# Tiny operations of a distance stage: one input moved from SBUF to PSUM

## The chip, the cores and the metric

One core of a Trainium2 chip runs the whole kernel. The metric is the device time of one execution in microseconds. The kernel before has a median of 861.8 us in 3 runs (858.34 to 862.65).

## The reference

32 batches of tokens `x` (256 tokens of 256 values) attend to 77 context rows each, not by a softmax but by dynamic time warping: the Euclidean distances of all pairs, a cumulative cost, and the path through it, along which context rows are added to the tokens. After that a mixture of experts with one expert for each token follows.

```python
def _pairwise_euclidean(a, b):
    aa = jnp.sum(a * a, axis=-1)[:, None]
    bb = jnp.sum(b * b, axis=-1)[None, :]
    ab = a @ b.T
    return jnp.sqrt(jnp.maximum(aa + bb - 2.0 * ab, 0.0))
...
row0 = jnp.cumsum(D[0])
r = d_ij + jnp.minimum(jnp.minimum(up, left), diag)      # every later cell of the cost
...
expanded = jnp.zeros((T_large, d)).at[j_idx].add(small[i_idx] * valid)
...
x = x + _L0_xattn_ref(ctx_1024, _layernorm(x, axis=-1))
x = x + _L0_ffn_ref(_layernorm(x, axis=-1), Wr, br, ln_g, ln_b, W1, b1, W2, b2)
```

`_layernorm` subtracts the mean and divides by sqrt(variance + 1e-5). The expert part takes the expert with the largest router logit, two products with a ReLU between, and a gate.

## The kernel before, in words

The kernel runs in stages: distances (0 to 147 us), the cost table of the time warping (from 161 us), the walk back along the path, the moving of context rows with the router and a sort of the tokens by expert, and the expert products (from 412 us). While the table is built, ScalarE and TensorE split the expert weights into halves of two precisions.

The change touches the distance stage alone. It treats one batch in a step. Every engine has its own instruction stream, written out by `pipeline`: a list of pairs (lag, function), so that in step s a function with lag k handles batch s - k, in the order of the list. The x rows have four buffers (`AR`); SyncE's `reload_x` issues the load of batch b + 4 once VectorE has normalised batch b (`xn_ready`), then `reload_c` and `store_dist` follow on the same queue. ScalarE's queue issues 1 MB of expert weights every fourth batch (`load_w1`).

VectorE's step, in its order: `invert` (L752, one over the deviation, 128x2), `square_dist` (L815, reads the distances from a bank), `newton_product` (L756), `moments` (L746), `newton_square` (L761), `inverse_root` (L821, a first guess of one over a root, 77x256), `newton_apply` (L766, the refined one over the deviation, times -2, in `rstd_2`), `statistics` (L740, two of them, which wait for the x load), `normalise` (L807, two of them), `norm_square` (L773), `norm` (L779, the norm of each token, `xx`). L756, L761, L766, L773 and L779 work on 128x2 elements, 8 bytes in each partition, and all their operands lie in SBUF (`w_mem` in the rows). L786 and L790, in the first step alone, read sums of the router weights from bank 7.

TensorE's step: `turn_logits` (L1216), `products` (L1200 the distances, L1204 the norms added to them, L1208 the context logits, 77x8), `turn` (L1182 and L1188, transposes of the context rows and of the normalised tokens). ScalarE's step: `deviations` (L554, waits for L746), `keep_rows` (L575 and L576, reads what the products left), `take_root` (L589), `keep_logits`, `squares`, `square_root` (L594), `read_turned` (L567 and L569). GpSimd's step: three operations on 77x256 elements in SBUF, L482, L485 and L493, which finish the distances; L482 waits for L594. Each engine counts its results in semaphores, on which the others wait.

Batches alternate between two sets of PSUM banks by parity u: 0 and 1, 2 and 3, 4 and 5, and 6 and 7 for the context logits, of which 8 columns are used.

Of the kernel before, what the change touches and what calls it, by code (L numbers as in the profile page):

```python
# [24 lines left out]
ACT = mybir.ActivationFunctionType  # L25
# [3 lines left out]
B, S, T, D = 32, 256, 77, 256  # L29
E, F = 8, 1024  # L30
W0 = 96
TW = W0 + E
NTOK = B * S
KD = D // P
KF = F // P
EPS = 1e-5
# [3 lines left out]
AR = 4  # L40
AT = S // P
# [29 lines left out]
def after(eng, sem, count):  # L71

    if not (isinstance(count, int) and count <= 0):
        eng.wait_ge(sem, count)


def pipeline(eng, count, per, stages, peel=1):

    def step(i, q):
        for lag, stage in stages:
            back = (q - lag) // per
            if isinstance(i, int) and not 0 <= i * per + q - lag < count:
                continue
            stage(i + back if back else i, (q - lag) % per)

    full = count // per
    for s in range(peel * per):
        step(s // per, s % per)  # L90
    if full > peel + 1:
        with eng.Fori(peel, full - 1) as i:
            for q in range(per):
                step(i, q)
    for s in range(max(full - 1, peel) * per, count + max(lag for lag, _ in stages)):
        step(s // per, s % per)
# [21 lines left out]
def build(nc, x, ctx, w_router, b_router, ln_g, ln_b, w1, b1, w2, b2, out):  # L118
# [4 lines left out]
    with ExitStack() as stack:  # L123
        def sb(name, shape, dt=F32):
            return stack.enter_context(nc.sbuf_tensor(name, shape, dt))
# [6 lines left out]
        bank = [stack.enter_context(nc.psum_tensor(f"bank{n}", [P, 512], F32)) for n in range(8)]  # L132
        ident = sb("ident", [P, P])
        tri = sb("tri", [P, P], BF16)
        ones_h = sb("ones_h", [P, P], BF16)
        ones_f = sb("ones_f", [P, P])
# [12 lines left out]
        N_SMALL = E * KF + 2 * KD  # L149
        small_in = sb("small_in", [N_SMALL, P])  # L150
        small_t = sb("small_t", [P, N_SMALL])
        wr = sb("wr", [P, KD, E])
# [21 lines left out]
        c_logits = sb("c_logits", [P, B, E])  # L174
# [27 lines left out]
        area = Area(w2_mem)  # L202
# [4 lines left out]
        c_t = area(2, KD, TW)  # L207
# [8 lines left out]
        stats = area(AR, AT, 6)  # L216
        mv = area(B, AT, 2)
        dev = area(AR, AT)
        rstd = area(AR, AT)
        rstd_2 = area(B, AT)  # L220
        newton = area(AR, AT)
        xx = area(4, AT)
        cc = area(4, 1, parts=T)

        area = Area(w2_mem)
# [4 lines left out]
        area = Area(work)  # L230
# [8 lines left out]
        area = Area(work)  # L239
# [10 lines left out]
        area = Area(work)  # L250
# [19 lines left out]
        sig = Signals()  # L270
# [269 lines left out]
        def _(act):  # L540
            sc = nc.scalar
# [29 lines left out]
            def keep_rows(i, q):  # L571
                b, u = i * AR + q, q % 2
                after(act, sig["x_logits_done"], b - 3)
                act.wait_ge(sig["dist_done"], b + 1)
                sc.activation(l_rows[:, q, :], bank[4 + u][W0:TW, 0:S], ACT.Copy).then_inc(sig["l_rows_ready"], 1)  # L575
                sc.activation(c_logits[0:T, bass.ds(b, 1), :].rearrange("p b e -> p (b e)"), bank[6 + u][0:T, 0:E], ACT.Copy)\  # L576
                    .then_inc(sig["c_logits_kept"], 1)

            def keep_logits(i, q):
# [11 lines left out]
            def square_root(i, q):  # L591
                b, r = i * AR + q, q % 4
                act.wait_ge(sig["root_ready"], b + 1)
                sc.activation(root2[:, r, :], root[:, r, :], ACT.Square).then_inc(sig["root2_ready"], 1)  # L594

            pipeline(act, B, AR, [(1, deviations), (4, keep_rows), (6, take_root), (6, keep_logits), (2, squares), (6, square_root), (2, read_turned), (0, load_w1)], peel=B // AR)


            def weight_squares(n, name, e, junk):
                mem, _, at, _, column_n = places(ORDER.index((name, e)))  # L600
                after(act, sig[f"{name}_squared"], n)
                sc.activation(junk, mem[:, at:at + WSLOT], ACT.Square, accum_out=ssq[:, column_n:column_n + 1]).then_inc(sig[f"{name}_squared"], 1)
# [12 lines left out]
            def low(n):  # L615

                _, mem_h, _, to, _ = places(n)
                for j in range(CHUNKS):
                    m = CHUNKS * n + j
                    act.wait_ge(sig["lo_made"], m + 1)  # L620
                    sc.activation(mem_h[:, to + WSLOT + j * 512:to + WSLOT + (j + 1) * 512], LOW[j][:, :], ACT.Copy)\  # L621
                        .then_inc(sig["lo_kept"], 1)
# [105 lines left out]
        def _(dve):  # L728
            ve = nc.vector
# [33 lines left out]
            def newton_apply(i, q):  # L763

                dve.wait_ge(sig["newton_chain"], (i * AR + q) * 3 + 3)
                ve.scalar_tensor_tensor(out=rstd_2[:, i * AR + q, :], in0=newton[:, q, :], scalar=-3.0, in1=rstd[:, q, :], op0=ALU.add, op1=ALU.mult)\  # L766
                    .then_inc(sig["rstd_ready"], 1)

            def norm_square(i, q):
                b = i * AR + q  # L770
                after(dve, sig["dist_done"], b - 3)
                dve.wait_ge(sig["rstd_ready"], b + 1)
                ve.tensor_tensor(xx[:, q, :], rstd_2[:, b, :], rstd_2[:, b, :], ALU.mult).then_inc(sig["xx_squared"], 1)  # L773

            def norm(i, q):

                b = i * AR + q
                dve.wait_ge(sig["xx_squared"], b + 1)
                ve.tensor_scalar(xx[:, q, :], xx[:, q, :], -0.25 * D * EPS, float(D), ALU.mult, ALU.add).then_inc(sig["xx_ready"], 1)  # L779

            def centre_router(i, q):

                if isinstance(i, int) and i * AR + q == 0:
                    dve.wait_ge(sig["a_cleared"], 4)
                    dve.wait_ge(sig["small_t_done"], 1)
                    ve.tensor_copy(small_t[:, :], bank[7][:, 384:384 + N_SMALL]).then_inc(sig["small_kept"], 1)  # L786
                    dve.wait_ge(sig["wr_sum_done"], 1)
                    for u in range(2):
                        for c in range(KD):
                            ve.scalar_tensor_tensor(out=c_t[:, u, c, W0:TW], in0=bank[7][:, 0:E], scalar=-1.0 / D, in1=wr[:, c, :],  # L790
                                                    op0=ALU.mult, op1=ALU.add).then_inc(sig["wr_centred"], 1)

            def small_terms(i, q):
# [24 lines left out]
            def inverse_root(i, q):  # L818
# [3 lines left out]
                    .then_inc(sig["rsq_ready"], 1)  # L822

            pipeline(dve, B, AR, [(2, invert), (5, square_dist), (2, newton_product), (1, moments), (2, newton_square),
                                  (5, inverse_root), (2, newton_apply), (0, statistics),
                                  (2, normalise), (2, norm_square), (2, centre_router), (2, small_terms), (2, norm)], peel=B // AR)
            link(ve.scalar_tensor_tensor(out=spread[:, :], in0=mv.rearrange("p b t m -> p (b t) m")[:, :, 1], scalar=EPS, in1=rstd_2.rearrange("p b t -> p (b t)"),
                                         op0=ALU.add, op1=ALU.mult))
# [336 lines left out]
        def _(pe):  # L1165
            te = nc.tensor
            pe.wait_ge(sig["ones_made"], 1)
            pe.wait_ge(sig["small_loaded"], 16 * 5)
            for c in range(KD):
                last = te.matmul(bank[7][:, 0:E], ones_f[:, :], wr[:, c, :], start=(c == 0), stop=(c == KD - 1))  # L1170
            last.then_inc(sig["wr_sum_done"], 1)
            pe.wait_ge(sig["ident_made"], 1)

            te.transpose(bank[7][:, 384:384 + N_SMALL], small_in[:, :], ident[0:N_SMALL, 0:N_SMALL]).then_inc(sig["small_t_done"], 1)

            def turn(i, q):
                b, u = i * AR + q, q % 2
# [13 lines left out]
            def products(i, q):  # L1191
                b, u = i * AR + q, q % 2
                after(pe, sig["d2_ready"], b - 1)
                after(pe, sig["c_logits_kept"], b - 1)
                if isinstance(b, int) and b == 0:
                    pe.wait_ge(sig["wr_centred"], 2 * KD)
                pe.wait_ge(sig["ct_read"], b + 1)
                pe.wait_ge(sig["xt_read"], b + 1)
                for c in range(KD):
                    te.matmul(bank[4 + u][0:TW, 0:S], c_t[:, u, c, :], x_t[:, u, c, :], start=(c == 0), stop=(c == KD - 1))  # L1200

                pe.wait_ge(sig["xx_ready"], b + 1)
                for t in range(AT):
                    te.matmul(bank[4 + u][0:T, t * P:(t + 1) * P], xx[:, q, t:t + 1].to_broadcast([P, T]), ident[:, :], start=False, stop=True,  # L1204
                              skip_group_check=True)

                for c in range(KD):
                    last = te.matmul(bank[6 + u][0:T, 0:E], c_t[:, u, c, 0:T], c_t[:, u, c, W0:TW], start=(c == 0), stop=(c == KD - 1))  # L1208
                last.then_inc(sig["dist_done"], 1)

            def turn_logits(i, q):
# [5 lines left out]
                last.then_inc(sig["x_logits_done"], 1)  # L1217

            pipeline(pe, B, AR, [(6, turn_logits), (3, products), (2, turn)], peel=B // AR)


# [156 lines left out]
```

## Time and profile before

| | |
|---|---|
| median of 3 runs | 861.8 us |
| the profiled execution | 862.98 us |
| its span | 861.1 us |
| VectorE busy | 634.8 us, 74% of the span |
| TensorE busy | 668.5 us, 78% |
| ScalarE busy | 428.7 us, 50% |
| GpSimd busy | 279.0 us, 32% |

All rows come from one profiled execution; the 1.9 us between its span and its time lie outside of the instructions. DVE is VectorE, ACT ScalarE, POOL GpSimd, PE TensorE's products, SPq and ACTq the instructions of SyncE and ScalarE that issue DMAs. An instruction counts as busy from its start to its end, also while the hardware holds it up. In a timeline a row is the start, the duration, the engine, line, operation, output and inputs, and how many were merged.

### The profile page before, as it was taken

Reading aid. Unit: us, or ns where it says so; the run is one execution under the profiler, and the core shown is the slowest. Engines: PE = TensorE matmul, PEld = TensorE weight load, DVE = VectorE, ACT = ScalarE, POOL = GpSimd, SP = SyncE. Lnnn points to the kernel's source line nnn. Section 1 sums busy time; section 2 is a strip of 40 time slices with the busy share of each in tenths; the row PEclk is TensorE's granted clock in tenths of the full one; section 3 lists DMA queues with packets and bytes.
Section 4 is the critical chain, followed back from the end, with each engine's and each line's share of the span. In section 5 each row is a group of like instructions: output and inputs, shape, how many; then the busy total and the mean of one; then the engine's idle time right before and its main releaser. Section 6 shows DMA issues by size and latency. Waiting matters only on the chain.

```text
span 861.1 us, 18396 instructions
## 1 busy us (share of the span) xinstructions
PE 668.5 (78%) x5073; PEld 549.0 (64%) x5074; DVE 634.8 (74%) x1880; ACT 428.7 (50%) x929; POOL 279.0 (32%) x429
## 2 busy tenths in 40 slices
PE   4777665008885578750599999999999999999993
PEld 3655554003332267640489998998988999899983
DVE  5999875499998869993467777777777777777762
ACT  2777654756877535430344444444444444444440
POOL 4556543256630005777002222222222221222211
PEclk9999986558998776665699999999999999999997
DMA  4656773641041063786301111111111111111000
GB/s 159 196 158 213 179 156 47 178 140 17 15 115 32 0 210 97 247 266 204 89 27 31 51 51 50 49 49 47 46 31 45 49 49 50 51 51 51 29 10 1
DMA packets 74262, 76.08 MB, mean 88 GB/s; under 512 B 25896, under 2 KB 67821, under 8 KB 73966
## 3 DMA queue, kind: packets, MB, share of 16 engines
q1 hardware_dynamic: 64374, 49.74, 21.4%
q0 software_dynamic: 6944, 17.01, 5.7%
q10 hardware_dynamic: 2880, 8.55, 3.2%
q8 instruction: 31, 0.51, 0.2%
q14 instruction: 33, 0.27, 0.1%
HBM read 52.16 MB, written 23.22 MB: 88 GB/s over the span
## 4 chain that ended last, share of the span: by engine, by line
PE 53%; DVE 23%; POOL 9%; issue 6%; DMA 6%; SPq 1%; ACT 1%; DVEq 0%; POOLq 0%; ACTq 0%
PE bank L1317 8%; PE bank L1318 8%; PE bank L1319 8%; PE bank L1336 8%; PE bank L1335 8%; PE bank L1334 8%; POOL sorted_rows L523 7%; DVE work L951 4%; DVE work L875 3%; DMA w_mem<-in_x 3%; POOL work L506 2%; DVE w_mem L807 2%; PE bank L1301 2%; DVE w_mem L740 1%; DMA work<-w_mem 1%
## 5 line engine op out<-in xcount | busy, mean ns | idle before, releaser
L720 ACT ACTIVATE work<-bank,b_s,relu_scale 128x256 f32<-128x256 f32 x312 | 159.0, 559 | 203.0 <-PE bank L1319 198.5
L532 POOL DMA_INDIRECT out<-work x78 | 86.2, 1105 | 356.3 <-DVE work L1157 335.6
L1317 PE MATMUL bank<-work,w_mem 128*128 128x256 f16 x624 | 171.2, 274 | 1.1 <-DVE work L1130 1.1
L1319 PE MATMUL bank<-work,w_mem 128*128 128x256 f16 x624 | 171.1, 274 | 0.0
L1318 PE MATMUL bank<-work,w_mem 128*128 128x256 f16 x624 | 171.1, 274 | 0.0
L1334 PE MATMUL bank<-w_mem 128*128 x624 | 170.1, 273 | 0.0
L1336 PE MATMUL bank<-w_mem 128*128 x624 | 170.1, 273 | 0.0
L1335 PE MATMUL bank<-w_mem 128*128 x624 | 170.1, 273 | 0.0
L1140 DVE CAST w_mem<-work 128x512 f16<-128x512 f32 x156 | 66.3, 425 | 117.4 <-ACT work L720 116.0
L1142 DVE TENSOR_TENSOR w_mem<-work,w_mem 128x512 f16<-128x512 f32 x156 | 108.0, 692 | 5.4
L1235 PE MATMUL bank<-w_mem,diag 128*128 128x512 f32 x128 | 69.9, 629 | 21.0 <-ACT w_mem L621 10.5
L523 POOL DMA_INDIRECT sorted_rows<-work x48 | 46.5, 969 | 79.6 <-DVE work L1067 65.6
L1317 PEld LDWEIGHTS bank<-work,w_mem 128*128 x624 | 61.4, 98 | 9.0 <-issue 1.5
L1319 PEld LDWEIGHTS bank<-work,w_mem 128*128 x624 | 61.4, 98 | 7.4
L1318 PEld LDWEIGHTS bank<-work,w_mem 128*128 x624 | 61.4, 98 | 7.3
L1335 PEld LDWEIGHTS bank<-w_mem 128*128 128x128 f16 x624 | 61.1, 98 | 7.1
L1334 PEld LDWEIGHTS bank<-w_mem 128*128 128x128 f16 x624 | 61.1, 98 | 7.1
L1336 PEld LDWEIGHTS bank<-w_mem 128*128 128x128 f16 x624 | 61.1, 98 | 7.0
L709 ACT ACTIVATE work<-bank,b_s,g_s 128x256 f32<-128x256 f32 x78 | 39.8, 560 | 49.9 <-PE bank L1301 49.9
L1263 PE MATMUL bank<-b_all,work 128*128 128x256 f32 x128 | 47.0, 536 | 11.3 <-DMA b_all<-in_ctx 5.2
L1235 PEld LDWEIGHTS bank<-w_mem,diag 128*128 128x128 f32 x128 | 24.2, 199 | 48.8 <-issue 41.5
L1200 PE MATMUL bank<-w_mem 128*104 128x256 f32 x128 | 38.3, 426 | 18.6 <-ACT w_mem L569 18.6
(215 smaller groups left out, 1236.9 us busy)
## 6 DMA issues: line engine op xcount, KB each, us to landing
work<-sorted_rows SPq DMA_DIRECT2D x39, 260.0 KB, 2.7
w_mem<-in_x SPq DMA_DIRECT2D x32, 256.0 KB, 3.2
w_mem<-in_L_ffn_W ACTq DMA_DIRECT2D x8, 1024.0 KB, 6.9
w_mem<-in_L_ffn_W SPq DMA_DIRECT2D x8, 1024.0 KB, 9.3
work<-in_x SPq DMA_DIRECT2D x6, 1024.0 KB, 7.1
w_mem<-in_ctx SPq DMA_DIRECT2D x32, 77.0 KB
b_all<-in_ctx SPq DMA_DIRECT2D x8, 308.0 KB
sorted_rows<-pad_rows SPq DMA_DIRECT2D x9, 260.0 KB, 3.5
```

Of the source, the lines that this page charges most:

```text
L523: gp.indirect_dma_start(sorted_dram, bass.IndirectOffsetOnAxis(ap=slot[:, g % SETS, t:t + 1], axis=0), rows[g % SETS][:, t, :], None).then ...
L532: gp.indirect_dma_start(out_rows, bass.IndirectOffsetOnAxis(ap=tile_in[:, q, t, C_ID:C_ID + 1].bitcast(I32), axis=0), y_o[:, q % OUTS, t, ...
L720: last = sc.activation(h_f[:, j, (c % 2) * TR:(c % 2 + 1) * TR], bank[1 + j][:, (c % 2) * TR:(c % 2 + 1) * TR], ACT.Relu, bias=b1_s[:, bas ...
L1140: ve.tensor_copy(hi, h_f[:, j, :]).then_inc(sig["h_hi_ready"], 1)
L1142: ve.tensor_tensor(lo, h_f[:, j, :], hi, ALU.subtract).then_inc(sig["hs_ready"], 1)
L1235: te.matmul(LOW[j][:, :], diag[:, n % 2, :], mem_f[:, at + j * 512:at + (j + 1) * 512], start=True, stop=False)
L1317: te.matmul(to, hi, x_hi[:, u, d, :], start=(d == 0), stop=False)
L1318: te.matmul(to, hi, x_lo[:, u, d, :], start=False, stop=False)
L1319: last = te.matmul(to, lo, x_hi[:, u, d, :], start=False, stop=(d == KD - 1))
L1334: te.matmul(to, h_hi[:, u, c, ts], hi, start=(c == 0 and t == 0), stop=False)
L1335: te.matmul(to, h_hi[:, u, c, ts], lo, start=False, stop=False)
L1336: last = te.matmul(to, h_lo[:, u, c, ts], hi, start=False, stop=(c == KF - 1 and t == TT - 1))
```

## The change

`rstd` moves from SBUF into bank 7, and two new tiles lie beside it: `turned` and `turned_2`. `newton_apply` writes `turned` there. A new function `keep_rstd` copies it into `rstd_2` in SBUF; it stands in VectorE's list after `statistics` and before `normalise`. `norm_square` multiplies `turned` (PSUM) with `rstd_2` (SBUF) into `turned_2` (PSUM), and `norm` reads `turned_2` and writes `xx` in SBUF. The wait for `dist_done` moves from `norm_square` to `norm`.

As bank 7 is taken, the context logits of both parities share bank 6, 8 columns each, and the sums of the router weights move to bank 6. TensorE now waits ahead of the context logits of batch b, behind the other products, until ScalarE has read those of batch b - 1; before, it waited ahead of all products, for those of batch b - 2.

```diff
-        rstd = area(AR, AT)
+        rstd, turned, turned_2 = (bank[7][:, n * AR * AT:(n + 1) * AR * AT].rearrange("p (b t) -> p b t", b=AR) for n in range(3))
...
-                sc.activation(c_logits[0:T, bass.ds(b, 1), :]..., bank[6 + u][0:T, 0:E], ACT.Copy)\
+                sc.activation(c_logits[0:T, bass.ds(b, 1), :]..., bank[6][0:T, u * E:(u + 1) * E], ACT.Copy)\
...
             def newton_apply(i, q):
-                ve.scalar_tensor_tensor(out=rstd_2[:, i * AR + q, :], in0=newton[:, q, :], scalar=-3.0, in1=rstd[:, q, :], op0=ALU.add, op1=ALU.mult)\
-                    .then_inc(sig["rstd_ready"], 1)
+                ve.scalar_tensor_tensor(out=turned[:, q, :], in0=newton[:, q, :], scalar=-3.0, in1=rstd[:, q, :], op0=ALU.add, op1=ALU.mult)\
+                    .then_inc(sig["turned_ready"], 1)
+
+            def keep_rstd(i, q):
+                dve.wait_ge(sig["turned_ready"], i * AR + q + 1)
+                ve.tensor_copy(rstd_2[:, i * AR + q, :], turned[:, q, :]).then_inc(sig["rstd_ready"], 1)
 
             def norm_square(i, q):
                 b = i * AR + q
-                after(dve, sig["dist_done"], b - 3)
                 dve.wait_ge(sig["rstd_ready"], b + 1)
-                ve.tensor_tensor(xx[:, q, :], rstd_2[:, b, :], rstd_2[:, b, :], ALU.mult).then_inc(sig["xx_squared"], 1)
+                ve.tensor_tensor(turned_2[:, q, :], turned[:, q, :], rstd_2[:, b, :], ALU.mult).then_inc(sig["xx_squared"], 1)
 
             def norm(i, q):
+                after(dve, sig["dist_done"], b - 3)
                 dve.wait_ge(sig["xx_squared"], b + 1)
-                ve.tensor_scalar(xx[:, q, :], xx[:, q, :], -0.25 * D * EPS, float(D), ALU.mult, ALU.add).then_inc(sig["xx_ready"], 1)
+                ve.tensor_scalar(xx[:, q, :], turned_2[:, q, :], -0.25 * D * EPS, float(D), ALU.mult, ALU.add).then_inc(sig["xx_ready"], 1)
...
             pipeline(dve, B, AR, [(2, invert), (5, square_dist), (2, newton_product), (1, moments), (2, newton_square),
-                                  (5, inverse_root), (2, newton_apply), (0, statistics),
+                                  (5, inverse_root), (2, newton_apply), (0, statistics), (2, keep_rstd),
                                   (2, normalise), (2, norm_square), (2, centre_router), (2, small_terms), (2, norm)], peel=B // AR)
...
             def products(i, q):
                 after(pe, sig["d2_ready"], b - 1)
-                after(pe, sig["c_logits_kept"], b - 1)
...
+                after(pe, sig["c_logits_kept"], b)
                 for c in range(KD):
-                    last = te.matmul(bank[6 + u][0:T, 0:E], c_t[:, u, c, 0:T], c_t[:, u, c, W0:TW], start=(c == 0), stop=(c == KD - 1))
+                    last = te.matmul(bank[6][0:T, u * E:(u + 1) * E], c_t[:, u, c, 0:T], c_t[:, u, c, W0:TW], start=(c == 0), stop=(c == KD - 1))
                 last.then_inc(sig["dist_done"], 1)
```

## Rows read from the trace of the kernel before

**Rows 1.** Windows, 60 to 80 us: busy us by engine, clock, DMA share, GB/s

```profile
60.00:80.00 20.00, 14.56 (x106) 11.59 (x106) 19.83 (x73) 13.59 (x51) 12.17 (x17) 1.00 0.53 160
```

**Rows 2.** Groups by line, VectorE, 45 to 95 us: busy us, mean ns, idle before

```profile
L766 DVE SCALAR_TENSOR_TENSOR w_mem<-w_mem 128x2 f32<-128x2 f32 x13 | 8.3, 636 | 0.0
L779 DVE TENSOR_SCALAR w_mem<-w_mem 128x2 f32<-128x2 f32 x14 | 8.2, 588 | 0.5
L756 DVE SCALAR_TENSOR_TENSOR w_mem<-w_mem 128x2 f32<-128x2 f32 x13 | 6.1, 470 | 0.0
```

**Rows 3.** Timeline, VectorE and GpSimd in one step of mid-stage

```profile
60.60 0.74 POOL L485 TENSOR_TENSOR w_mem<-w_mem 77x256 f32<-77x256 f32 x1
60.86 0.50 DVE L756 SCALAR_TENSOR_TENSOR w_mem<-w_mem 128x2 f32<-128x2 f32 x1
...
61.48 0.28 DVE L821 TENSOR_SCALAR w_mem<-w_mem 77x256 int32<-77x256 int32 x1
61.48 0.86 POOL L493 TENSOR_TENSOR w_mem<-w_mem 77x256 f32<-77x256 f32 x1
...
61.69 0.68 DVE L766 SCALAR_TENSOR_TENSOR w_mem<-w_mem 128x2 f32<-128x2 f32 x1
...
63.60 0.73 POOL L482 TENSOR_TENSOR w_mem<-w_mem 77x256 f32<-77x256 f32 x1 [1.25 <-ACT w_mem L594]
...
63.77 0.58 DVE L779 TENSOR_SCALAR w_mem<-w_mem 128x2 f32<-128x2 f32 x1
```

**Rows 4.** Timeline, VectorE, a step in which GpSimd is idle

```profile
108.95 0.46 DVE L815 TENSOR_SCALAR w_mem<-bank,w_mem 77x256 f32<-77x256 f32 x1
109.33 0.15 DVE L756 SCALAR_TENSOR_TENSOR w_mem<-w_mem 128x2 f32<-128x2 f32 x1
...
109.87 0.74 DVE L740 BATCH_NORM_STATS2 w_mem<-w_mem 128x6 f32<-128x256 f32 x2
110.53 0.71 DVE L807 TENSOR_SCALAR w_mem<-w_mem 128x256 f32<-128x256 f32 x2
111.17 0.15 DVE L773 TENSOR_TENSOR w_mem<-w_mem 128x2 f32<-128x2 f32 x1
111.35 0.17 DVE L779 TENSOR_SCALAR w_mem<-w_mem 128x2 f32<-128x2 f32 x1
...
111.51 0.46 DVE L815 TENSOR_SCALAR w_mem<-bank,w_mem 77x256 f32<-77x256 f32 x1
```

**Rows 5.** Timeline, SyncE's queue, the x load issued at 29.31

```profile
29.31 0.37 SPq L306 DMA_DIRECT2D w_mem<-in_x  x1
```

**Rows 6.** Chain of waits, 95 to 160 us: start, us, what

```profile
98.47 7.85 DMA w_mem<-in_x
...
116.86 9.21 DMA w_mem<-in_x
...
150.89 10.01 DMA work<-w_mem
```

**Rows 7.** Timeline, VectorE, first step: four operations on a bank

```profile
12.81 0.37 DVE L790 SCALAR_TENSOR_TENSOR w_mem<-bank,wr 128x8 f32<-128x8 f32 x4
```

**Rows 8.** Timeline, TensorE, two products of steps with GpSimd idle

```profile
22.55 1.08 PE L1200 MATMUL bank<-w_mem 128*104 128x256 f32 x4 [0.78 <-ACT w_mem L569]
...
25.68 1.08 PE L1200 MATMUL bank<-w_mem 128*104 128x256 f32 x4 [0.56 <-ACT w_mem L569]
```

**Rows 9.** Timeline, VectorE, two wide operations in other steps

```profile
38.63 0.82 DVE L821 TENSOR_SCALAR w_mem<-w_mem 77x256 int32<-77x256 int32 x1
...
126.75 1.75 DVE L807 TENSOR_SCALAR w_mem<-w_mem 128x256 f32<-128x256 f32 x2
```

**Rows 10.** The page's DMA issues: engine, count, KB each, median us to landing

```profile
w_mem<-in_x SPq DMA_DIRECT2D x32, 256.0 KB, 3.2
```

**Rows 11.** Timeline, ScalarE and TensorE, the context logits of one step

```profile
62.27 0.17 ACT L576 ACTIVATE c_logits<-bank 77x8 f32<-77x8 f32 x1
...
62.70 0.38 PE L1208 MATMUL bank<-w_mem 128*77 128x8 f32 x4
```

More of the change, by code:

```diff
@@ L575, in keep_rows @@
                 sc.activation(l_rows[:, q, :], bank[4 + u][W0:TW, 0:S], ACT.Copy).then_inc(sig["l_rows_ready"], 1)
-                sc.activation(c_logits[0:T, bass.ds(b, 1), :].rearrange("p b e -> p (b e)"), bank[6 + u][0:T, 0:E], ACT.Copy)\
+                sc.activation(c_logits[0:T, bass.ds(b, 1), :].rearrange("p b e -> p (b e)"), bank[6][0:T, u * E:(u + 1) * E], ACT.Copy)\
                     .then_inc(sig["c_logits_kept"], 1)
@@ L785, in centre_router @@
                     dve.wait_ge(sig["small_t_done"], 1)
-                    ve.tensor_copy(small_t[:, :], bank[7][:, 384:384 + N_SMALL]).then_inc(sig["small_kept"], 1)
+                    ve.tensor_copy(small_t[:, :], bank[6][:, 384:384 + N_SMALL]).then_inc(sig["small_kept"], 1)
                     dve.wait_ge(sig["wr_sum_done"], 1)
@@ L789, in centre_router @@
                         for c in range(KD):
-                            ve.scalar_tensor_tensor(out=c_t[:, u, c, W0:TW], in0=bank[7][:, 0:E], scalar=-1.0 / D, in1=wr[:, c, :],
+                            ve.scalar_tensor_tensor(out=c_t[:, u, c, W0:TW], in0=bank[6][:, 0:E], scalar=-1.0 / D, in1=wr[:, c, :],
                                                     op0=ALU.mult, op1=ALU.add).then_inc(sig["wr_centred"], 1)
@@ L1169, in _ @@
             for c in range(KD):
-                last = te.matmul(bank[7][:, 0:E], ones_f[:, :], wr[:, c, :], start=(c == 0), stop=(c == KD - 1))
+                last = te.matmul(bank[6][:, 0:E], ones_f[:, :], wr[:, c, :], start=(c == 0), stop=(c == KD - 1))
             last.then_inc(sig["wr_sum_done"], 1)
             pe.wait_ge(sig["ident_made"], 1)
-            te.transpose(bank[7][:, 384:384 + N_SMALL], small_in[:, :], ident[0:N_SMALL, 0:N_SMALL]).then_inc(sig["small_t_done"], 1)
+            te.transpose(bank[6][:, 384:384 + N_SMALL], small_in[:, :], ident[0:N_SMALL, 0:N_SMALL]).then_inc(sig["small_t_done"], 1)
             def turn(i, q):
```

## The prediction

> **What bounds the kernel now.** I read the table by windows first, then the groups of VectorE's instructions by line, then the timeline of one step on VectorE and GpSimd side by side, and last the chain of waits. The table shows where the change acts: the distance stage, the first 147 us, in which VectorE is busy 19.83 of 20 us in mid-stage while TensorE has 14.56, ScalarE 13.59 and GpSimd 12.17 [rows 1]. The groups then show something odd: among operations on 128x2 elements, which can hardly compute for long, L766 takes 636 ns, L779 588 and L756 470 in mean [rows 2]. The timeline gives the reason. GpSimd's L485 runs from 60.60 to 61.34, and VectorE's L756, begun at 60.86, ends at 61.36; L493 ends at 62.34 and L766 at 62.37; L482 ends at 64.33 and L779 at 64.35 [rows 3]. Each tiny operation ends 20 to 30 ns behind the GpSimd operation that it met, so what lasts is a hold-up, not the work. VectorE is "busy" with waiting. Where GpSimd stands idle, L779 takes 0.17 us and L756 0.15, and a whole step of VectorE, from one L815 to the next, takes 111.51 - 108.95 = 2.56 us [rows 4].
>
> The step with the hold-ups: the x load issued at 29.31 [rows 5] and that at 98.47 [rows 6] are 18 steps apart, (98.47 - 29.31) / 18 = 3.84 us each. From 98.47 on it is another matter: the chain then lies on x loads, three of which take 6.7 to 9.21 us (the first and the last are shown), and the stage ends in the transfer at 150.89, behind which the table of the next stage starts [rows 6]. So a microsecond off the 18 steps is a microsecond off the end, as long as the loads do not take it back.
>
> **The change part by part.**
>
> *The three hold-ups.* L756 and L766 read `newton` or `mv` from SBUF and `rstd` now from PSUM; L779 reads `turned_2` from PSUM. Each keeps at most one SBUF tensor as input. Without the hold-up I cost each at its unheld time: the sum of what is won is the difference between the steps, 3.84 - 2.56 = 1.28 us at most, if nothing else were in the way.
>
> The Trainium skill, "SBUF — State Buffer", section "Who interferes with whom", says that a VectorE instruction with at most one SBUF input, outside the two-port modes, does not contend with GpSimd. The held three agree with the other half of that rule; no row here shows a VectorE operation with one SBUF and one PSUM tensor beside a running GpSimd operation. By that rule the three are free; if it fails, the third rival below follows.
>
> *Cost of PSUM operands.* The nearest rows differ. L790, which reads a bank and an SBUF tensor on 128x8, follows its like every (0.37 - 0.155) / 3 = 0.07 us, taking one at about its neighbours' 0.15 us [rows 7], as short as an SBUF operation. But L815, from a bank, holds the engine 109.33 - 108.95 = 0.38 us for 256 elements, while one L740 from SBUF takes (110.53 - 109.87) / 2 = 0.33 [rows 4]. So the price lies between 0 and 0.05 us for an operation. I take 0, since L790 is the nearer in size.
>
> The Trainium skill, "VectorE: DVE Perf Modes", section on the TRN2 errata, speaks against the change here: it gives PSUM sources 120 cycles where SBUF sources have 58. Six operations of a step would by it grow by an estimated 0.065 us each, 0.39 us; the rows give 0 to 0.05 each.
>
> *The added copy.* `keep_rstd` is a seventh tiny operation between L740 and L807, and the normalisation now waits for it at once. A dependent pair of tiny operations stands 111.35 - 111.17 = 0.18 us apart [rows 4]; that is its whole cost, as the copy's own wait, on L766, is over behind L740's 0.66 us. Queued behind it on VectorE are L807 and with it TensorE's transposes. VectorE's floor becomes 2.56 + 0.18 = 2.74 us. Bounds: 0.07 (it overlaps) to 0.25.
>
> *What is late next.* Two other limits lie between 2.74 and 3.84. First, TensorE's products and transposes and ScalarE's read of the latter form a ring: from L1200 at 22.55 to L1200 at 25.68 it takes 3.13 us while GpSimd is idle and VectorE has slack [rows 8]. No step gets below that. Second, two wide operations stay held, as they read and write SBUF alone: L821 took 0.82 us once instead of 0.28 [rows 3, 9], and the pair of L807 1.75 [rows 9] instead of 0.71 [rows 4]. If VectorE and GpSimd again fall into step, the ring runs L821 0.21 [rows 3], L766 0.07, L740 0.66, the copy 0.18, L807 111.17 - 110.53 = 0.64, then GpSimd's L482 0.73, 0.14 between, L485 0.74, at whose end the next L821 starts: 3.37 us. So the step will lie between 3.13 and 3.37; I take 3.3, as the kernel before shows that the two engines do lock. Won: 18 x (3.84 - 3.3) = 9.7 us; with the bounds, 8.5 to 12.8.
>
> *Loads.* An x load is issued when L807 of a batch ends and wanted by L740 two steps later. That lead is now 2 x 3.84 - 0.66 - 0.64 = 6.4 us and will be 2 x 3.3 - 0.66 - 0.18 - 0.64 = 5.1. The median load needs 3.2 us [rows 10] and stays hidden; those behind a weight load may not. I charge 1 us for the four of these in the steps; at most (7.85 - 5.1) x 4 = 11 if all were as late as the one at 98.47 [rows 6]. The last steps, from 98.47, are paced by load, L740, L807, next load, in which VectorE's tiny operations have no part: nothing won or lost there, with bounds of 4 us either way.
>
> *The shared bank.* Context logits of both parities lie in one bank, so TensorE waits before L1208 until ScalarE's L576 of the batch before has read it. L576 ends at 62.44 and L1208 starts at 62.70 [rows 11]: there are 0.26 us to spare, and L576 hangs on L746, which comes earlier when L756 and L779 are not held. Cost 0; queued behind the wait are the transposes of the next batch, so each 0.1 us of lateness would be 1.8 us. The router's sums moved to bank 6 are read before the first product: 0.
>
> *Start.* The first steps have GpSimd idle and nothing to win; the copy adds 0.18 there, hidden under the 3.13 us ring; without that cover 7 x 0.18 = 1.3 us.
>
> Sum: 862.98 - 9.7 + 1 = 854.3 us on the profiled execution. That lies 1.2 us above the median of 861.8, so I forecast 853 us.
>
> **The rivals.**
>
> *Loads take it back* (chance 0.11). For it: a lead of 5.1 us against loads of 6.7 to 9.21 at the end [rows 6]. Against: the median load leaves 1.9 us of the new lead. Four late weight loads at 1.5 us each more and the end 0.5 longer leave 9.7 - 6.5 = 3.2 won: 858.6.
>
> *PSUM operands are dear* (0.10). For it stands L815's 0.05 us, against it L790. At 0.05 for each of six operations VectorE's floor rises to 3.04, and the ring through GpSimd, with L766 and the copy in it, to 3.47. Won 18 x (3.84 - 3.47) - 1 = 5.7: 856.1. By the 0.065 estimated from the Trainium skill's page on the perf modes it would be 3.50 and 856.7.
>
> *It does not do what it says* (0.06). If an operation that reads SBUF and PSUM is held like one that reads SBUF twice, the step keeps its 3.84 and gains the copy's 0.18, unless the hold covers it: 0 to 3.2 us more, 861.8 to 865.
>
> *The hold-up moves to the wide operations* (0.07), the slower side. Place: L821 and L807. Price, from the held rows: L821 0.82 - 0.28 = 0.54, the pair 1.75 - 0.71 = 1.04 [rows 3, 4, 9], so 2.74 + 1.58 = 4.32 us and 18 x 0.48 = 8.6 us more: 870. It decides from the point where both together lose over 1.1 us in each step. Against it: GpSimd's three operations take 2.3 us of a step, and after a held L821 the time to L807, 0.21 + 0.07 + 0.66 + 0.18 = 1.12, just lets L493 (0.86) pass.
>
> **How the numbers follow.** My forecast has the remaining 0.66. The range runs from the short ring, 3.13 us, with 2 us more from the end (861.8 - 12.8 - 2 = 847) to beyond the first rival: 859.5. About 0.5% of this kernel, 4.3 us, is what can be told from no change, so faster means under 857.5. Faster: 0.66 + 0.10 and a little of the first rival, 0.78. Same: the rest of it and the third rival, 0.15. Slower: 0.07.
>
> **What would show it.** Right: L756, L766 and L779 near 0.15 us in mid-stage; the x issues 3.1 to 3.4 us apart; some L821 and L807 still held; VectorE's busy share below 19.8 of 20 or filled by L807; L1208 not waiting on L576; the last L842 some 9 us earlier, and all behind it merely moved. Wrong: tiny operations that still end with GpSimd's; a step under 3.1 (the TensorE ring misread); L740 waiting for x loads in mid-stage; a stage that ends as late as before although its steps are shorter.

## The result and the profile after

The changed kernel has a median of 858.98 us (852.73 to 865.65, 20 runs) beside 861.88 (857.13 to 864.72) of the kernel before on the same chips. The medians lie 2.9 us apart; the ratio is 0.9953, with a 95% interval of 0.9934 to 0.9972, so the change gains 2.4 to 5.7 us, 4.1 at its middle. One of the 20 runs fell into a slower state, and the ratio leaves it out. The forecast was 853, with a range of 847 to 859.5; the sign was right, the size was not: 4 us came where 9 were forecast. The profiled execution took 855.76 us (span 853.9), 7.2 less than that of before. The transfer that ends the distance stage starts 4.2 us earlier (150.89 to 146.65); the other 3 us of that one execution came later, in stages that the change does not touch, and why is not shown.

The groups of VectorE's instructions, 45 to 85 us, answer to [rows 2] (busy us, mean ns, idle before; by the shift of the lines L825 is L821 of before, L811 is L807, L783 is L779, L819 is L815, L776 is L773):

```profile
L811 DVE TENSOR_SCALAR w_mem<-w_mem 128x256 f32<-128x256 f32 x22 | 10.5, 521 | 1.2
...
L825 DVE TENSOR_SCALAR w_mem<-w_mem 77x256 int32<-77x256 int32 x11 | 5.7, 519 | 0.0
...
L783 DVE TENSOR_SCALAR w_mem<-bank 128x2 f32<-128x2 f32 x11 | 1.8, 160 | 1.2
...
L766 DVE SCALAR_TENSOR_TENSOR bank<-w_mem,bank 128x2 f32<-128x2 f32 x11 | 1.7, 151 | 0.0
...
L756 DVE SCALAR_TENSOR_TENSOR w_mem<-w_mem,bank 128x2 f32<-128x2 f32 x10 | 1.4, 142 | 0.0
```

The three holds are gone: 636, 588 and 470 ns became 151, 160 and 142. The timeline shows L756 beside a running GpSimd operation, and below it the wide L825, which stays held:

```profile
63.69 0.72 POOL L482 TENSOR_TENSOR w_mem<-w_mem 77x256 f32<-77x256 f32 x1 [3.49 <-ACT w_mem L594]
...
64.02 0.14 DVE L756 SCALAR_TENSOR_TENSOR w_mem<-w_mem,bank 128x2 f32<-128x2 f32 x1
...
85.48 0.72 POOL L485 TENSOR_TENSOR w_mem<-w_mem 77x256 f32<-77x256 f32 x1
85.51 0.83 DVE L825 TENSOR_SCALAR w_mem<-w_mem 77x256 int32<-77x256 int32 x1
```

L756, with one input in SBUF and one in PSUM, is through at 64.16 while GpSimd runs to 64.41. L825, with input and output in SBUF, outlasts GpSimd's end at 86.20 by 0.14 us. L756 is the case of the rule that the prediction cites from the Trainium skill, "SBUF — State Buffer", section "Who interferes with whom": the trace agrees. L825 has a single SBUF input and is held all the same; by that rule it would have to run in a two-port mode, which no row shows.

Where the time went is seen in the chain of waits (start, us, what), with the x loads on it, and in SyncE's timeline (the first row):

```profile
29.70 0.37 SPq L306 DMA_DIRECT2D w_mem<-in_x  x1
```
```profile
36.24 5.70 DMA w_mem<-in_x
...
50.68 6.90 DMA w_mem<-in_x
...
58.52 1.83 DVE w_mem L811 x2
...
94.72 8.90 DMA w_mem<-in_x
...
113.20 8.81 DMA w_mem<-in_x
...
146.65 8.57 DMA work<-w_mem
```

From 29.70 to 94.72 the same 18 steps as in [rows 5, 6] take 65.02 us, 3.61 each, instead of 3.84. From there to the last transfer it takes 51.93 us, before 52.42. So 4.1 us were won in the steps, 0.4 lost ahead of them, and the rest of the stage stayed as it was. In mid-stage (25 to 94 us) an x load lands in this time, from its issue:

```profile
DMA to landing us min/median/max: 2.5/2.8/6.9
```

The median is no problem. The late ones are the x loads that are issued next after a weight load, four in the steps of each kernel:

| | landing of the four, us | VectorE's waits for them, us |
|---|---|---|
| before, issued at 36.82, 52.09, 67.55, 83.00 | 4.9, 6.2, 5.1, 4.0 | none |
| after, issued at 36.24, 50.68, 66.64, 81.30 | 5.7, 6.9, 6.0, 5.0 | 1.23, 1.79, 1.03, none |

VectorE's waits for x, 11.6 us in 7 cases before, are now

```profile
DVE w_mem L740 <- DMA w_mem<-in_x: 17.9, 10, 3.8
```

and 4.3 us of it, 4 cases, stand between 25 and 94.7 us (the three above and one of 0.3 ahead of the 18 steps), where before it was 0.2. What follows the longest wait is seen on VectorE and TensorE: the pair of L811 at 58.52, in the chain above, met GpSimd and took 1.83 us instead of the 0.73 of an undisturbed pair, and TensorE's rows follow:

```profile
60.49 0.63 PE L1192 MATMUL bank<-ident,w_mem 128*128 128x128 f32 x4 [2.95 <-DVE w_mem L811]
...
61.90 2.00 PE L1203 MATMUL bank<-w_mem 128*104 128x256 f32 x4 [0.56 <-ACT w_mem L569]
```

TensorE idled for 2.95 us until that late normalisation was done, and its next four products took 2.00 us instead of the 1.08 of [rows 8]; the granted clock of the window 60 to 80 us is 0.91 of the 2.4 GHz where it was 1.00, that is, it stood at 1.2 GHz for a part of it.

### The profile page after: what moved, and what is told of

Read it like the earlier page. It is cut to its first block, busy times and chain, and to the rows that moved or that the text cites. A ratio compares the mean times of both kernels' runs of the same rounds, so it can differ in the third digit from the quotient of the medians.

```text
span 853.9 us, 18398 instructions
## 1 busy us (share of the span) xinstructions
PE 666.0 (78%) x5073; PEld 547.0 (64%) x5074; DVE 620.6 (73%) x1912; ACT 429.0 (50%) x929; POOL 276.0 (32%) x429
## 4 chain that ended last, share of the span: by engine, by line
PE 55%; DVE 21%; POOL 9%; DMA 7%; issue 5%; SPq 1%; ACT 1%; DVEq 0%; POOLq 0%; ACTq 0%
PE bank L1321 8%; PE bank L1323 8%; PE bank L1322 8%; PE bank L1340 8%; PE bank L1338 8%; PE bank L1339 8%; POOL sorted_rows L523 7%; DMA w_mem<-in_x 5%; DVE work L955 4%; DVE work L879 3%; POOL work L506 2%; PE bank L1305 2%; DVE w_mem L811 2%; PE bank L1203 1%; DVE w_mem L740 1%
## 5 line engine op out<-in xcount | busy, mean ns | idle before, releaser
L1267 PE MATMUL bank<-b_all,work 128*128 128x256 f32 x128 | 44.6, 513 | 12.9 <-DMA b_all<-in_ctx 6.6
```

## The experiments

The theory (A): each hold taken away makes the step shorter, and with it the lead of the x loads, so that loads issued behind 1 MB of weights come late. Rivals: (B) the DMA engines are full and the data cannot come sooner, (C) the shared bank, or TensorE's clock alone, ate the gain. Each run had its own runs of the kernel before on the same chip; the ratios are to these.

**Deeper x buffers, with the change and without.**

```diff
-        xg = area(AR, AT, D)
+        XR = 8
+        xg = area(XR, AT, D)
...
-                if not isinstance(b, int) or b < B - AR:
+                if not isinstance(b, int) or b < B - XR:
                     sp.wait_ge(sig["xn_ready"], b + 1)
-                    load_x(b + AR, q)
+                    load_x(b + XR, q)
```

> The kernel after with eight x buffers instead of four, so that a load of x is issued six steps ahead of its use instead of two. Theory A (the lead of the x loads shrank with the step, and loads behind weight and cost-table transfers came late): VectorE no longer waits for x from 25 us on (17.9 us of such waits in the kernel after), every step is 3.25 to 3.5 us, the stage is some 12 us shorter, the kernel near 847 us. Theory B (the DMA engines are full, the data cannot come sooner): VectorE waits as long as before, 858 to 860. Theory C (the shared bank or TensorE's low clock took the gain): at most 1 us.

> The kernel before with eight x buffers. Theory A: its steps of 3.84 us already hide most loads, so only the waits at the end of the stage go (11.6 us of waits for x in all, some 7 of them from 98 us on): 855 to 857 us. Theory B: no change, 862. With the run of the kernel after with eight buffers it gives what the change is worth when no load is late: 18 to 28 steps by 0.4 to 0.55 us, 8 to 14 us.

Measured: 844.17 us with the change (ratio 0.9799, 0.9760 to 0.9838) and 855.22 without (0.9913, 0.9884 to 0.9943). Theory A named 847 and 855 to 857; B would have left 859 and 862. In the first the waits for x are those of the start alone:

```profile
DVE w_mem L745 <- DMA w_mem<-in_x: 4.3, 2, 2.7
```

With the x loads out of the way the change is worth 855.22 - 844.17 = 11 us (by the two ratios 1.1%, 9.8 us). As it stands it gives 4. The late loads cost the kernel before 7 us (0.9%) and the kernel after 13 (0.9953 - 0.9799 = 1.5%); where in the stage, the runs with eight context buffers show below.

One thing went against A: not every step took 3.25 to 3.5 us. In the profiled execution, the longest of its six, one took 4.21 (x issues at 56.02 and 60.23), although no x was waited for:

```profile
58.48 1.73 DVE L816 TENSOR_SCALAR w_mem<-w_mem 128x256 f32<-128x256 f32 x2
58.52 0.72 POOL L497 TENSOR_TENSOR w_mem<-w_mem 77x256 f32<-77x256 f32 x1 [1.09 <-DMA dist_rows<-w_mem]
...
61.76 1.84 PE L1208 MATMUL bank<-w_mem 128*104 128x256 f32 x4 [0.56 <-ACT w_mem L573]
```

GpSimd's L497 (L493 of before) had waited 1.09 us for a store of distances, the pair of L816 (L807 of before) met it and took 1.73 us, and TensorE's next products took 1.84. By these rows a late store does to a step what a late load does; it is one case, and no run isolates it. The 18 steps of this execution (32.11 to 93.96) take 3.44 us each.

**The weight loads cut up**, with four x buffers: 256 KB in each step instead of 1 MB in every fourth.

```diff
-                if q == 0:
-                    act.dma_start(w1_mem[:, bass.ds((i + 1) * WSLOT, WSLOT)]..., w1[bass.ds(i, 1), :, :]...)
+                act.dma_start(w1_mem[:, (i + 1) * WSLOT + q * 512:(i + 1) * WSLOT + (q + 1) * 512],
+                              w1[i, (q // 2) * P:(q // 2 + 1) * P, (q % 2) * 512:(q % 2 + 1) * 512])
```

> The kernel after with four x buffers, its 1 MB expert-weight loads cut into four of 256 KB, one in each step. Theory A: a load of x then finds at most 256 KB ahead of it instead of 1 MB, lands within 4 us up to the cost-table transfers, and the waits in mid-stage go, those after 95 us stay in part: 853 to 856 us. Theory B: the same bytes, no change, 858 to 860.

Measured: 854.91 us (0.9916, 0.9888 to 0.9944), within what A said and against B: the same bytes in other portions. The 18 steps (27.81 to 90.77) take 3.50 us each instead of 3.61. Not all waits went: 13.6 us in 5 cases were left, but only one of them, of 0.7 us, stands between 25 and 94.7 us; the longest, 5.6 us, ends at 110.71, in the last steps, as A expected.

**The shared bank alone.**

```diff
-                after(pe, sig["c_logits_kept"], b - 1)
...
+                after(pe, sig["c_logits_kept"], b)
                 for c in range(KD):
-                    last = te.matmul(bank[6 + u][0:T, 0:E], ...)
+                    last = te.matmul(bank[6][0:T, u * E:(u + 1) * E], ...)
```

> The kernel before with only the context logits of both parities in one bank and the wait moved behind the other products; nothing else of the change. Theories A and B: no change, within 1 us of 862, and L1208 does not wait for ScalarE. Theory C: 2 to 4 us slower, with L1208 waiting for L576.

Measured: 861.0 us, ratio 0.9990 (0.9967 to 1.0013): nothing. In the kernel after, ScalarE has read the logits 0.72 us before TensorE's next ones, where it was 0.26 [rows 11]:

```profile
86.52 0.17 ACT L576 ACTIVATE c_logits<-bank 77x8 f32<-77x8 f32 x1
...
87.41 0.38 PE L1212 MATMUL bank<-w_mem 128*77 128x8 f32 x4
```

The first half of C falls. Its second half, the clock, does not explain the loss alone: in the kernel after, the slow products stand behind a wait for a load, and the run with eight x buffers has the same 0.91 in its window 60 to 80 us, without a wait for x, and still gains. What the low clock costs by itself is not shown.

**Eight context buffers as well**, `cg` made eight deep in the same way as `xg`. The profiled execution with eight x buffers had this on its chain:

```profile
94.45 11.51 DMA w_mem<-in_ctx
```

> The kernel after with eight x buffers and eight context buffers. In the run with eight x buffers alone the chain lay on one context load that took 11.5 us, from 94.45, and TensorE fell to the low clock behind it. Theory A (late loads): that wait goes too, and the kernel takes 2 to 6 us less than the 844.2 us of that run: 838 to 842. Rival (the cost-table transfers or the steps themselves set the end of the stage): within 1 us of 844.

> The kernel before with eight x and context buffers: with the 845.4 us of the kernel after with the same buffers it says what the change is worth when no load is late. Theory A: its steps stay 3.84 to 3.87 us, the time is within 2 us of the 855.2 of eight x buffers alone, and the difference is 8 to 13 us, as 27 steps by 0.48 us (3.84 less 3.355) say. Rival (the buffers alone do the work and the change adds little): under 5 us of difference.

Measured: 845.42 us (0.9815, 0.9789 to 0.9841) with the change, 856.2 (0.9935, 0.9912 to 0.9959) without. The context loads brought nothing, and A's 838 to 842 did not come: that profiled execution was the longest of its six (852.52 us where the median is 844.17), and I took one late load for the rule. The difference between with and without is 10.8 us, as A said (the two ran on different chips; by the ratios, each to the kernel before on its own chip, it is 1.2%, 10.3 us). Since no x load is waited for in these steps, they are the place to read the pure step:

```profile
45.28 0.39 SPq L309 DMA_DIRECT2D w_mem<-in_x  x1
...
92.25 0.39 SPq L309 DMA_DIRECT2D w_mem<-in_x  x1
```

14 steps in 46.97 us, 3.355 each; without the change 10 steps from 59.79 to 98.45, 3.87 each.

Where the deep buffers give their time is seen when the stage is cut at the two x issues that stand 18 steps apart, behind the same two batches in each kernel (one profiled execution each, us):

| | start of the 18 steps | the 18 steps | from there to the last transfer |
|---|---|---|---|
| before | 29.31 | 69.16 | 52.42 |
| after | 29.70 | 65.02 | 51.93 |
| before, eight x and context buffers | 29.90 | 68.55 | 45.05 |
| after, eight x and context buffers | 31.58 | 60.67 | 41.42 |

With four buffers the change wins 4.1 us in the 18 steps and 0.5 behind them, with eight 7.9 and 3.6, less 1.7 at the start. So the 11 us that it is worth with deep buffers are not all lost in mid-stage: a part lies in the last steps, which wait for loads in both kernels with four buffers.

**GpSimd's operations cut short**, in both kernels with deep buffers: 8 of 256 columns in all three, of which one is shown.

```diff
-                gp.tensor_tensor(corr[:, r, :], d2[:, r, :], root2[:, r, :], ALU.subtract)
+                gp.tensor_tensor(corr[:, r, 0:8], d2[:, r, 0:8], root2[:, r, 0:8], ALU.subtract)
```

> The kernel after with eight x and context buffers, GpSimd's three operations of a step cut to 8 of 256 columns, so most distances are left out; read the steps alone. If the wide operations L821 and L807 of the kernel before are still held by GpSimd: L821 falls from a mean near 0.5 us to 0.28 and the pair of L807 to 0.71, and the step from 3.3 us to the 3.13 us of the ring through TensorE and ScalarE. Rival (the step of 3.3 us has another cause): no change of the step.

> The kernel before with eight x and context buffers, GpSimd's three operations cut to 8 of 256 columns, so most distances are left out; read the steps alone. If the operations on 128x2 elements are held by running GpSimd operations: L756, L766 and L779 fall to about 0.15 us without any operand moved to PSUM, and the step to the ring's 3.13 us, the same as in the kernel after. Rival (they are slow by their SBUF operands): they stay near 0.5 us and the step near 3.8.

The groups of the kernel without the change, 45 to 85 us (L764, L774 and L787 are L756, L766 and L779 of the kernel before):

```profile
L787 DVE TENSOR_SCALAR w_mem<-w_mem 128x2 f32<-128x2 f32 x13 | 2.2, 169 | 0.4
...
L774 DVE SCALAR_TENSOR_TENSOR w_mem<-w_mem 128x2 f32<-128x2 f32 x13 | 1.9, 150 | 0.0
...
L764 DVE SCALAR_TENSOR_TENSOR w_mem<-w_mem 128x2 f32<-128x2 f32 x13 | 1.9, 146 | 0.0
```

With all operands still in SBUF they take 0.15 to 0.17 us: GpSimd's running operations were the hold, not the place of the operands by itself. With the change the wide L833 (L821 of before) falls from 666 ns with full GpSimd operations to

```profile
L833 DVE TENSOR_SCALAR w_mem<-w_mem 77x256 int32<-77x256 int32 x13 | 3.7, 282 | 0.0
```

and the step, in SyncE's timeline,

```profile
28.09 0.37 SPq L309 DMA_DIRECT2D w_mem<-in_x  x1
...
87.76 0.39 SPq L309 DMA_DIRECT2D w_mem<-in_x  x1
```

is 59.67 / 19 = 3.14 us, and the same 59.67 / 19 without the change (28.04 to 87.71). That is the ring of TensorE and ScalarE, read beforehand as 3.13 from [rows 8].

**The copy alone**, everything in SBUF.

```diff
+            def keep_rstd(i, q):
+                dve.wait_ge(sig["turned_ready"], i * AR + q + 1)
+                ve.tensor_copy(rstd_2[:, i * AR + q, :], turned[:, q, :]).then_inc(sig["rstd_ready"], 1)
```

> The kernel before with the added copy alone: the refined one over the deviation goes to a second tile in SBUF and keep_rstd copies it into its place; all operands stay in SBUF. If the copy costs its 0.18 us in each of 18 steps: 3.2 us slower, 865. If the holds by GpSimd cover it, because VectorE then meets GpSimd's operations 0.18 us later and waits that much less: no change, 862.

Measured: 866.96 us (1.0062, 1.0032 to 1.0091), 5.3 us slower (2.8 to 7.8). The holds did not cover it. The 19 steps from 27.85 to 104.35 take 4.03 us each, 0.19 more, as estimated, but only in the mean: ten of them take 3.3 to 3.7 us and the others 3.8 to 5.6, so this run does not show the price of the copy by itself. The holds changed places:

```profile
L767 DVE SCALAR_TENSOR_TENSOR w_mem<-w_mem 128x2 f32<-128x2 f32 x10 | 4.7, 465 | 0.0
...
L778 DVE TENSOR_TENSOR w_mem<-w_mem 128x2 f32<-128x2 f32 x9 | 2.5, 273 | 0.0
```

L767 (L766 of before) lost some of its 636 ns, L778 (L773 of before) was held now and then, and so was the wide L812 (L807 of before), 556 ns in mean instead of 395.

**The change without its copy**, with deep buffers.

```diff
-                ve.scalar_tensor_tensor(out=turned[:, q, :], in0=newton[:, q, :], ..., in1=rstd[:, q, :], ...)
+                ve.scalar_tensor_tensor(out=rstd_2[:, i * AR + q, :], in0=newton[:, q, :], ..., in1=rstd[:, q, :], ...)
...
-                ve.tensor_tensor(turned_2[:, q, :], turned[:, q, :], rstd_2[:, b, :], ALU.mult)
+                ve.tensor_tensor(turned_2[:, q, :], rstd_2[:, b, :], rstd_2[:, b, :], ALU.mult)
```

> The kernel after with eight x and context buffers and without the copy: newton_apply writes rstd_2 in SBUF itself, and norm_square reads rstd_2 twice (two SBUF inputs) into PSUM, from where norm reads it. If the copy and its two dependent pairs are part of the loop of VectorE and GpSimd (3.355 us a step in the run with the copy): the step falls by about 0.24 us, to the ring's 3.14, over some 25 steps 5 us: 840. Rival (norm_square, again with two SBUF inputs, meets GpSimd's L482 and is held for up to 0.7 us): the step grows to 3.5 to 3.8 and the time to 849 to 856.

The groups and the x issues (L815 is L807 of before, L780 the squaring):

```profile
L815 DVE TENSOR_SCALAR w_mem<-w_mem 128x256 f32<-128x256 f32 x24 | 14.4, 640 | 0.0
...
L780 DVE TENSOR_TENSOR bank<-w_mem 128x2 f32<-128x2 f32 x13 | 2.0, 156 | 0.0
```
```profile
48.61 0.39 SPq L309 DMA_DIRECT2D w_mem<-in_x  x1
...
86.28 0.39 SPq L309 DMA_DIRECT2D w_mem<-in_x  x1
```

37.67 / 12 = 3.14 us: the step is at the ring, and the squaring, though it reads SBUF twice, is not held: it falls between two GpSimd operations (in one step L492 ends at 60.99, L780 starts at 61.06 and L500 at 61.13). The wide L815 is held more than ever, and costs nothing, as VectorE no longer sets the step. The time is 842.74 us (0.9790, 0.9767 to 0.9814), 2.7 less than with the copy (on another chip; 0.25% by the ratios) where I expected 5; the intervals overlap, so the gain of the whole is likely, not certain, while that of the step is plain.

**The weight loads cut up, on top of the rest.**

> The kernel after with eight x and context buffers and the weight loads in four parts, one a step. Theory A: with the deep buffers no load is waited for any more in mid-stage, so cutting the weight loads brings nothing further: within 2 us of 845. Rival (weight loads delay something else, the distance stores or the cost table): 840 or less.

> The kernel after with eight x and context buffers, without the copy, and with the weight loads in four parts: the three edits that helped, together. If they add up (0.979 without the copy; cutting the weight loads gave 0.003 more on top of the deep buffers): 0.976, 840 to 842 us beside a kernel before of 862. Rival (the step stands at the ring's 3.14 us and no load is waited for, so cutting the weight loads can add nothing more): 0.979.

Measured: 842.67 us with the copy (0.9787, 0.9761 to 0.9813; 0.9815 without the cut) and 839.66 without it (0.9738, 0.9701 to 0.9774; 0.9790 without the cut). Both times the cut gives 0.003 to 0.005, both times the intervals meet; I had expected nothing of it in the first (it came out 2.7 us lower, between what A and the rival named) and 0.003 in the second. The versions with and without the cut ran on different chips. What it would relieve is open: the steps are at their limits in both. The last one is the fastest version of all, 22 us under the kernel before.

## Why the prediction missed

The step that failed is *Loads*: "I charge 1 us for the four of these in the steps". They cost 18 x (3.61 - 3.355) = 4.6 us, of which the three waits in the table of the result make up 1.23 + 1.79 + 1.03 = 4.05. The lead, worked out as 5.1 us, was nearly right: VectorE was ready for these three loads 4.5, 5.1 and 5.0 us after their issue. Had they landed as in the kernel before, in 4.9, 6.2 and 5.1 us, the waits would have come to 1.6 us, near the charge. But in the shorter step each landed 0.7 to 0.9 us later. Why is not shown; they were issued 0.7 to 2.5 us behind their weight load, where it had been 2.5 to 3.1. The other 0.6 us I put down, from the rows alone, to what follows the longest wait: a wide pair held for 1.1 us by GpSimd, which had itself just waited 1.48 us for a store of distances, and TensorE's slower products. In the sum, the steps were to win 9.7 - 1 = 8.7 us and won 4.1: 3.6 of the difference are the loads, 1.0 the step taken as 3.3 us instead of 3.355.

The rival "Loads take it back", with 858.6 us and a chance of 0.11, is what happened. That it comes so near to the measured 858.98 is partly luck: it counted four loads at 1.5 us and an end 0.5 us longer; three came, and the end was 0.5 us shorter. The experiments with deep buffers and with smaller weight loads show that late loads took most of what was missing.

*The three hold-ups* were right: 142 to 160 ns, and the hold is GpSimd's, as the run with short GpSimd operations shows. *What is late next* was right in the first limit: the ring at 3.13 us measured 3.14. The second, the loop of VectorE and GpSimd at 3.37, measured 3.355 in undisturbed steps, and I took 3.3 between them. That 3.37 came so close is partly luck, as the path is another. The kernel after with eight x and context buffers (L833 is L821 of before, L819 is L807, L489 is L482, L601 is L594):

```profile
66.39 0.84 DVE L833 TENSOR_SCALAR w_mem<-w_mem 77x256 int32<-77x256 int32 x1
...
68.73 0.73 POOL L489 TENSOR_TENSOR w_mem<-w_mem 77x256 f32<-77x256 f32 x1 [0.77 <-ACT w_mem L601]
...
69.89 0.58 DVE L833 TENSOR_SCALAR w_mem<-w_mem 77x256 int32<-77x256 int32 x1
```

The sum let L482 start where L807 ends. Here L489 starts when ScalarE's L601 has ended, while the pair of L819 still runs to 68.88. The chain of waits lies on VectorE alone: its own work of 2.92 us and the hold of L833, 0.56 and 0.30 us in turn, give steps of 3.49 and 3.22.

*Cost of PSUM operands*: none for one operation (L766 151 ns, beside 150 with all operands in SBUF and GpSimd out of the way). The estimate of 0.065 us for each from the Trainium skill, "VectorE: DVE Perf Modes", does not show in the durations. But *the added copy* and the operations behind it were priced too low, as the distances between dependent operations show:

```profile
87.00 0.14 DVE L771 COPY w_mem<-bank 128x2 f32<-128x2 f32 x1
87.24 0.73 DVE L811 TENSOR_SCALAR w_mem<-w_mem 128x256 f32<-128x256 f32 x2
87.89 0.16 DVE L776 TENSOR_TENSOR bank<-bank,w_mem 128x2 f32<-128x2 f32 x1
88.16 0.16 DVE L783 TENSOR_SCALAR w_mem<-bank 128x2 f32<-128x2 f32 x1
```

It is 0.24 us from the copy to L811, where 0.18 was forecast; this is not PSUM's doing, as with the copy in SBUF alone it is 0.25 (55.59 to 55.84 in that run). From L776 to L783, through PSUM, it is 0.27, where [rows 4] had 0.18. So VectorE's own work is 2.92 us instead of the forecast 2.74. That counts, as this work sets the undisturbed step: without the copy the step fell from 3.355 to 3.14.

*The shared bank* cost nothing, as forecast, and so did the end of the stage, paced by loads: 51.93 us instead of 52.42.

## What to carry to other kernels

A tiny operation that takes 0.5 us may be held and not slow: look which engine's instruction ends just before it does, and take away one of its SBUF inputs. Before counting what a shorter step gains, work out the lead of every prefetch in the new step, and compare it with the slowest loads, not the median, with a margin, as these can land later in the new step: here 4.6 of the 18 x (3.84 - 3.355) = 8.7 us were lost to loads that the slower step had hidden. Deeper buffers gave most of them back.

## What the runs showed of the hardware that was not expected

The dependent pair of the squaring and the norm stands 0.27 us apart through PSUM (L776, L783) and 0.18 through SBUF (L773, L779 of before), while one such operation takes about the same 0.15 us in both. And operations with a single input in SBUF are held by GpSimd like those with two: L779 of before, 0.59 us in mean instead of 0.17, and L825, on integers, 0.83 us instead of 0.28; the prediction had counted on the second.
